# Residual stage of a graph network kernel: where the sum of normed row and attention is formed

### What is the reference?

```python
h = jnp.maximum(_layernorm(x, axis=-1), 0.0)
# in the first layer, called with x = h:
h_attn = (wV / (Z + 1e-06)).reshape(N, D)      # wV, Z: sums over the edges that end in a row
h = x + h_attn
h = _batchnorm(h, bn1_g, bn1_b)
h2 = jax.nn.relu(h @ W1 + b1)
h2 = h2 @ W2 + b2
h = h + h2
h = _batchnorm(h, bn2_g, bn2_b)
```

### Which lines change?

GpSimd forms only `attn`. TensorE multiplies `h` and then `attn` by the identity matrix into the same PSUM columns, the second product accumulating onto the first, in place of one transposition of `h1`. The tile `h1` and its semaphore go; GpSimd's multiplication and ScalarE's `h` now wait for `turned` of six groups ago.

```diff
@@ gpsimd
                     pool.wait_ge(inv_ready, s.done)
+                    if s.had(R):
+                        pool.wait_ge(turned, free)
                     pool.tensor_tensor(
                         attn[0:r, s.slot, 0:n, :].rearrange("p t (h d) -> p t h d", h=H),
...
-                    pool.wait_ge(h_ready, s.done)
-                    pool.wait_ge(attn_ready, s.done)
-                    if s.had(R):
-                        pool.wait_ge(turned, free)
-                    pool.tensor_tensor(h1[0:r, s.slot, 0:n, :], h[0:r, s.slot, 0:n, :],
-                                       attn[0:r, s.slot, 0:n, :], ALU.add).then_inc(h1_ready, 1)
@@ scalar
                     act.wait_ge(shift_ready, s.done)
                     if s.had(R):
-                        act.wait_ge(h1_ready, free)
+                        act.wait_ge(turned, free)
@@ tensor
-                    pe.wait_ge(h1_ready, s.done)
+                    pe.wait_ge(h_ready, s.done)
+                    pe.wait_ge(attn_ready, s.done)
                     if s.had(2):
                         pe.wait_ge(h1T_ready, free)
                     for j in range(s.tiles):
-                        last = pe.transpose(banks[s.bank][:, j * r:(j + 1) * r], h1[0:r, s.slot, j, :],
-                                            k["ident"][0:r, 0:r])
+                        to = banks[s.bank][:, j * r:(j + 1) * r]
+                        pe.matmul(to, h[0:r, s.slot, j, :], k["ident"][0:r, 0:r], start=True, stop=False)
+                        last = pe.matmul(to, attn[0:r, s.slot, j, :], k["ident"][0:r, 0:r], start=False,
+                                         stop=True)
                     last.then_inc(turned, 1)
```

More of the change, by code:

```diff
@@ L1082, in residual_stage @@
         attn = sb("attn", [P, R, 4, D])
-        h1 = sb("h1", [P, R, 4, D])
         h1T = sb("h1T", [P, R, 512])
@@ L1092, in residual_stage @@
         weight_ready, inv_ready, attn_ready = sem("weight_ready"), sem("inv_ready"), sem("attn_ready")
-        h1_ready, turned, h1T_ready, h1T_measured = (
-            sem("h1_ready"), sem("turned"), sem("h1T_ready"), sem("h1T_measured"))
+        turned, h1T_ready, h1T_measured = sem("turned"), sem("h1T_ready"), sem("h1T_measured")
         held, act_held = sem("held"), sem("act_held")
```

### What did one profiled run look like?

The page is one execution under the profiler, slowest core; times in us unless marked ns, Lnnn a source line. Parts: engine busy times, 40 slices in busy tenths (PEclk is TensorE's granted clock), DMA queues, the critical chain, the costliest instruction groups (busy, mean ns, idle before and its releaser), DMA issues. The chain is left out here.

```text
span 3843.6 us, 63288 instructions
## 1 busy us (share of the span) xinstructions
PE 2559.5 (67%) x12933; PEld 1893.9 (49%) x12933; DVE 2566.0 (67%) x9742; ACT 1881.2 (49%) x5510; POOL 2499.2 (65%) x2263
## 2 busy tenths in 40 slices
PE   4866666666666666666662335999433577887898
PEld 3644455454545544555451222444222456677888
DVE  9775555555555555555556997666788444556998
ACT  0863333333333333333335886444699312346887
POOL 0027777777777777777775776777571477775343
PEclk9987776767787777777775556999655589999999
DMA  7003333333333333333334574034479423344576
GB/s 312 2 22 61 61 61 60 61 61 60 61 61 60 61 60 61 62 60 61 60 57 141 175 257 150 4 114 152 152 251 374 138 73 95 117 136 137 163 250 224
DMA packets 288195, 435.05 MB, mean 113 GB/s; under 512 B 58830, under 2 KB 135790, under 8 KB 284594
## 3 DMA queue, kind: packets, MB, share of 16 engines
q1 hardware_dynamic: 165232, 299.69, 23.2%
q0 software_dynamic: 106336, 106.13, 15.8%
q10 hardware_dynamic: 16354, 26.27, 1.9%
HBM read 253.23 MB, written 178.64 MB: 112 GB/s over the span
## 5 line engine op out<-in xcount | busy, mean ns | idle before, releaser
L757 POOL DMA_INDIRECT rows_in<-in_x_dram,ends x782 | 767.3, 981 | 494.9 <-POOLq L233 253.4
L763 POOL DMA_INDIRECT table<-group,target x391 | 630.2, 1612 | 145.0 <-issue 126.3
L922 ACT ACTIVATE h<-rows_in,negmean 128x128 f32<-128x128 f32 (+1 forms) x782 | 249.8, 390 | 500.9 <-DVE negmean L810 500.9
L1713 PE MATMUL bank<-e_g,e_hot 128*128 x2344 | 395.5, 319 | 124.6 <-DVE e_hot L1674 111.6
L1584 POOL DMA_INDIRECT order<-pair,order_at x391 | 374.5, 958 | 156.8 <-issue 131.3
L1654 POOL DMA_INDIRECT e_g<-g,e_order x391 | 375.1, 959 | 121.9 <-issue 105.4
L1002 PE MATMUL bank<-Wkv,hT 128*128 128x256 f32 (+1 forms) x782 | 358.8, 553 | 142.4 <-ACT hT L949 142.4
L1018 PE MATMUL bank<-message,same 128*128 128x144 f32 (+1 forms) x782 | 181.9, 365 | 402.6 <-DVE message L875 402.6
L1713 PEld LDWEIGHTS bank<-e_g,e_hot 128*128 128x128 f32 x2344 | 335.3, 209 | 185.1 <-issue 166.2
L1674 DVE TENSOR_SCALAR e_hot<-e_wide,e_key,block_base 128x256 f32<-128x256 f32 x586 | 262.7, 449 | 240.9 <-PE bank L1713 102.4
L799 DVE BATCH_NORM_STATS2 stat<-rows_in 128x6 f32<-128x128 f32 (+1 forms) x782 | 170.6, 281 | 376.0 <-DMA rows_in<-in_x_dram,ends 376.0
(11 more groups left out here) (228 smaller groups left out, 7186.9 us busy)
## 6 DMA issues: line engine op xcount, KB each, us to landing
table<-a_zeros SPq DMA_DIRECT2D x26, 1084.5 KB
b_acc<-table SPq DMA_DIRECT2D x97, 288.0 KB
attr<-in_edge_attr_dram SPq DMA_DIRECT2D x195, 128.0 KB
b_xg<-in_x_dram SPq DMA_DIRECT2D x97, 256.0 KB
d_xg<-in_x_dram SPq DMA_DIRECT2D x97, 256.0 KB
g<-d_g SPq DMA_DIRECT2D x97, 256.0 KB, 3.9
sums<-e_acc ACTq DMA_DIRECT2D x97, 256.0 KB
f_total<-sums SPq DMA_DIRECT2D x97, 256.0 KB
```

Source lines behind the costliest of these rows:

```text
L757: pool.indirect_dma_start(rows_in[0:s.rows, s.slot, j, end, :], None, x, bass.IndirectOffsetOnAxis(ends[0:s.rows, 2 * s.index + j, end:end ...
L763: pool.indirect_dma_start(table, bass.IndirectOffsetOnAxis(target[0:s.rows, 2 * s.index + j:2 * s.index + j + 1], 0), group[0:s.rows, s.sl ...
L922: last = act.activation(h[0:r, s.slot, a, :], rows_in[0:r, s.slot, a // 2, a % 2, :], ACT.Relu, bias=negmean[0:r, s.slot, a:a + 1])
L1713: last = pe.matmul(spans[:, bass.ds(bank + 4 * c, 4), :].rearrange("p a n -> p (a n)"), hot[:, i % HR, c * P:(c + 1) * P], rows, start=Fal ...
```

### How fast was the old version?

| | before |
|---|---|
| time, median of 3 runs | 3846.99 us (3846.95 to 3847.21) |
| the profiled execution: its time | 3845.38 us |
| its span | 3843.6 us |
| mean granted TensorE clock | 0.784 |
| busy over the span: PE, PEld | 2559.5 us (67%), 1893.9 us (49%) |
| busy over the span: DVE, ACT, POOL | 2566.0 us (67%), 1881.2 us (49%), 2499.2 us (65%) |
| residual stage, L1138 `h1` addition on POOL | 98 instructions, first 2058.9, last 2364.4 us |
| residual stage, L1232 transposes on PE | 392 records, 347/421/478 ns (least, median, most) |

### What happened to the run time?

The kernel now needs 1.3% less time.

The changed kernel takes 3794.51 us (3793.68 to 3796.11) against 3846.97 us (3845.83 to 3847.21) of the kernel before: 52.5 us less, a ratio of 0.9865 (95% interval 0.9848 to 0.9882). The profiled execution after has a span of 3792.4 us, 51.2 us shorter than before. Nearly all of it comes from the residual stage: the next stage's first ScalarE instruction starts at 2323.5 us, and started at 2374.2 us before, 50.7 us later.

The account below looks back on a forecast made before the run. The prediction took ScalarE as the bound at 2.56 us a group and allowed 2.7 us: 0.42 us times 98, about 41 us less, with 4 us taken back for TensorE, gave 3810 us, range 3794 to 3840 us.

Parts of the forecast that it names:

- the addition's hold on VectorE: Residual stage: VectorE's `b_shift` lasts 0.98 us, held up by GpSimd's 1.26 us addition; without it, about 0.2 us.
- the 0.56 us: Residual stage: ScalarE's `h` waits 0.56 us for `b_shift` in every group of four tiles.
- the next bound, 2.56 us: Residual stage: ScalarE, 3.12 us a group less its idle 0.56 us, becomes the bound at 2.56 us.
- the 2.7 us a group: Residual stage: expected time of a group after the change, 0.42 us less, times 98 groups about 41 us less.
- the 4 us taken back for TensorE: Residual stage: loss of 4 us for TensorE's slow phases, partly soaked up by six slots and the three-group lag.
- The remaining multiplication: Residual stage: GpSimd's multiplication runs beside other VectorE work and may delay `b_shift` a little; 2.7 us a group taken.
- its clock swing between the levels: Residual stage: TensorE's clock probably swings; eight products take about 3.4 us at the lower clock, 1.7 us at the higher.
- The way to a slower kernel: Residual stage: clock stays at 0.50, TensorE bounds at 3.4 to 3.5 us a group, about 3880 us; chance of slower 0.13.

### Why was the prediction right?

**The cause is the addition's hold on VectorE.** The main cause of the 52.5 us is that VectorE's `b_shift`, 4 elements a partition, no longer sits behind GpSimd's 1.26 us addition: its median went from 962 to 164 ns, and ScalarE, which had idled 0.56 us a group for it, runs on. The hold had closed a ring through two engines: the addition (1.26 us), then `b_shift`, which ended 0.01 to 0.03 us after it in 97 of 98 groups, then ScalarE's `h` (1.65 us), then the next addition, which needs `h`; with the gaps between them that is the 3.12 us of a group, in which neither GpSimd (73% busy) nor ScalarE (83%) was full; VectorE's 97% has the time of the hold in it. The prediction named the hold and the 0.56 us, and not the ring. Putting the addition back into the changed kernel, with a result that nothing reads, brought `b_shift` to 900 ns and the time to 3842.69 us. Leaving the addition out of the kernel before, with its four single transposes of `h` alone, gave 3794.05 us.

**The prediction left open by what the hold works; the runs narrowed it.** With one of `b_shift`'s two inputs, the means and variances, moved to PSUM and nothing else, it took 162 ns beside the running addition, and the kernel took 3808.77 us. This agrees with the Trainium skill, page "SBUF — State Buffer", section "Who interferes with whom": a VectorE instruction with two SBUF inputs contends with a GpSimd instruction that reads SBUF, and the one that is issued second waits for the whole of the first.

**ScalarE became the bound.** The prediction took ScalarE's time a group, 3.12 us less its 0.56 us of idle time, as the next bound, 2.56 us. That held: in the first groups, whose result stays in SBUF, ScalarE was busy 98.07 of 100 us at 2.50 us a group. The later groups, which are also stored, took 2.67 us, with the transfers' share at 0.91 and VectorE waiting for one of them now and then; no run shows by itself that the transfers set the pace there.

**Two terms were mis-sized:** the 2.7 us a group, with which the gain came to 41 us, and the 4 us taken back for TensorE, which brought it to 37 and the forecast to 3810 us. The mean was 2.62 us a group, so the step fell by 0.52 us and not by 0.42, and 97 steps gave 50.6 us; TensorE took nothing back. The remaining multiplication, which the prediction let delay `b_shift` a little, does so by less than that: it starts right behind VectorE's reciprocal, `b_shift` comes up near its end or after it, and the median of `b_shift` is 164 ns, the longest 287 ns. In two groups of the 98 it held a small copy, `in_deg`, for nearly its whole length instead (0.96 and 0.97 us). Both errors went the same way: the time of 3794.51 us is half a microsecond above the lower end of the range, 3794 us, and that it still lies inside is luck; the mechanism is not.

**TensorE cost nothing.** The prediction had its clock swing between the levels. The clock was 0.50 for the first products, from 2059 us, 0.77 from 2062 to 2064 us, where TensorE was busy throughout, and 0.99 and 1.00 over the two stretches of 100 and 120 us (2060 to 2160 and 2180 to 2300 us): it did not swing. A product started 0.42 us after the one before at the lower clock, as forecast, and 0.23 us after it at the higher; eight a group are then some 1.8 us of 2.5. The way to a slower kernel, a clock that stays low with products that take 3.4 us a group, did not come about, and no run shows what it would have cost. Nor is the gain that of the higher clock: with the addition left out, single transposes and the clock at 0.50 the time was the same, 3794.05 us.

### What carries over to other kernels?

Where a tiny VectorE instruction lasts as long as the tail of a GpSimd instruction beside it and ends with it, look for the cost of the GpSimd instruction at the engine that waits for the tiny one, and not in GpSimd's busy share. Before rewriting the work, see whether an operand of the held instruction can live in PSUM: one moved tile gave 37 of 52 us here. Then look at what VectorE issues next, since the hold passed to it here.

### What was not expected of the hardware?

- The hold is not for two inputs alone. With `b_shift` out of the way, `b_weight`, VectorE's small addition to the weights with one SBUF input and an SBUF result, rose from 168 to about 600 ns on average and ended with the addition; with its result in PSUM it took 194 ns beside the addition, and a copy of 4 elements from SBUF to SBUF rose from 170 to 402 ns (medians) behind the multiplication. The Trainium skill, page "SBUF — State Buffer", section "Who interferes with whom", names copies and `tensor_scalar` among the instructions that, with operands that meet certain conditions, can take the pair of ports that VectorE shares with GpSimd; these numbers agree, and show a hold at shapes of 4 and 32 elements a partition.
- The clock stayed at 1.00 where TensorE was busy only 65% of a 120 us window (78.44 us, with the addition put back), and at 0.50 with single transposes at 40% (48.01 of 120 us). No run separates the kind of instruction from the busy share.
